# Attention unit in an in-order TensorE stream: pv, q and o products in four equal portions between the scores

**Profiler page.** One profiled execution on the slowest core, in us unless ns is written; L12 is line 12 of the kernel. 1 busy time (PEld: TensorE's weight loads), 2 busy tenths in 40 slices (PEclk: granted clock), 3 DMA queues, 4 the chain that ended last, 5 costly groups with the idle time before them and its releaser, 6 DMA issues.

```text
span 495.8 us, 8712 instructions
## 1 busy us (share of the span) xinstructions
PE 452.0 (91%) x2129; PEld 204.9 (41%) x2129; DVE 383.1 (77%) x842; ACT 279.6 (56%) x690; POOL 264.3 (53%) x326
## 2 busy tenths in 40 slices
PE   3799999989869999989999999999999999888894
PEld 1255555444324444434444434444444344333452
DVE  4976665456788788888877888888778888868786
ACT  1244453256567667766666676666766676655420
POOL 5733332234766666566666665665666656654300
PEclk9999999998989999999999999999999999989998
DMA  7961002003897888898988888788888886666502
GB/s 246 346 205 50 0 9 76 1 1 72 164 184 167 167 165 167 166 165 167 179 165 169 164 163 166 168 172 167 167 168 172 154 168 129 127 127 108 106 2 85
DMA packets 180518, 68.70 MB, mean 139 GB/s; under 512 B 167632, under 2 KB 167760, under 8 KB 180368
## 3 DMA queue, kind: packets, MB, share of 16 engines
q1 hardware_dynamic: 180496, 68.45, 64.4%
HBM read 26.22 MB, written 1.05 MB: 55 GB/s over the span
## 4 chain that ended last, share of the span: by engine, by line
PE 36%; issue 22%; DVE 18%; POOL 8%; ACT 7%; DMA 4%; SPq 2%; POOLq 1%; DVEq 1%; ACTq 0%
PE scores L325 7%; POOL rms L1161 5%; PE pv L445 5%; PE o_proj L461 4%; DVE stage L962 4%; PE scores L429 4%; PE o_proj L325 4%; PE pv L325 4%; DVE ring L956 3%; DMA ctx_mem<-stage 3%; DVE stage L787 3%; ACT squares L677 2%; PE q_proj L416 2%; DVE w_parts L787 2%; ACT stage L684 2%
## 5 line engine op out<-in xcount | busy, mean ns | idle before, releaser
L1201 POOL TENSOR_SCALAR stage<-ring,inv_total 128x512 f16<-128x512 f32 x128 | 96.0, 750 | 128.2 <-DVE inv_total L949 125.4
L689 ACT ACTIVATE ring<-ring,neg_max 128x512 f32<-128x512 f32 x128 | 91.6, 715 | 80.5 <-DVE neg_max L956 80.5
L962 DVE SCALAR_TENSOR_TENSOR stage<-ring,inv_wide,stage 128x512 f16<-128x512 f32 x128 | 110.8, 865 | 14.2 <-POOL stage L1201 13.8
L445 PE MATMUL pv<-ctx_mem,vals 128*128 128x512 f16 x384 | 94.1, 382 | 15.4 <-DMA ctx_mem<-stage 15.3
L429 PE MATMUL scores<-kT,qT 128*128 (+1 forms) x384 | 103.5, 382 | 2.1 <-DVE normed L807 2.1
L461 PE MATMUL o_proj<-w_parts,stage 128*128 128x512 f16 x384 | 89.7, 384 | 6.5 <-DVE acc L973 3.6
L956 DVE CUSTOM_DVE_ANT_0 ring<-scores,mask 128x512 f32<-128x512 f32 x128 | 86.5, 676 | 7.5 <-PE scores L429 7.5
L1146 POOL TENSOR_TENSOR w_parts<-stage,w_parts 128x512 f16<-128x512 f32 (+1 forms) x68 | 79.5, 1169 | 6.7 <-issue 1.0
L445 PEld LDWEIGHTS pv<-ctx_mem,vals 128*128 (+1 forms) x384 | 36.1, 98 | 66.5 <-issue 27.7
L1161 POOL TENSOR_TENSOR rms<-ss_eps,neg_half 128x4 f32<-128x4 f32 x48 | 59.4, 1237 | 4.0
L461 PEld LDWEIGHTS o_proj<-w_parts,stage 128*128 128x128 f16 x384 | 37.4, 99 | 53.6 <-DVE stage L787 7.1
(11 more groups left out here) (98 smaller groups left out, 501.4 us busy)
## 6 DMA issues: line engine op xcount, KB each, us to landing
stage<-in_wq SPq DMA_DIRECT2D x36, 256.0 KB, 3.5
stage<-in_wo SPq DMA_DIRECT2D x32, 256.0 KB, 3.6
stage<-in_wk SPq DMA_DIRECT2D x8, 256.0 KB, 6.2
ctx_mem<-stage SPq DMA_TRANSPOSE x128, 3.2
stage<-in_wv SPq DMA_DIRECT2D x4, 256.0 KB, 5.0
ring<-in_wv SPq DMA_DIRECT2D x4, 256.0 KB, 7.7
acc<-in_x SPq DMA_DIRECT2D x1, 1024.0 KB, 10.6
stage<-in_ctx SPq DMA_DIRECT2D x1, 1024.0 KB, 5.3
```

Of the source, the lines that this page charges most:

```text
L445: last = nc.tensor.matmul(PV[:], vals[:, a, b * TB + k, ds(g, 1), :].rearrange("p o d -> p (o d)"), pT[:, tt % 2, s, k], start=(k == 0 and ...
L689: nc.scalar.activation(ring[:, h], ring[:, h], ACT.Exp, bias=neg_max[:, h:h + 1], scale=-1.0, accum_out=total[:, h:h + 1]).then_inc(exp_re ...
L962: nc.vector.scalar_tensor_tensor(probs[:, h, LO], ring[:, h], inv_wide[:, h:h + 1], probs[:, h, HI], ALU.mult, ALU.subtract).then_inc(p_lo, 1)
L1201: nc.gpsimd.tensor_scalar(probs[:, h, HI], ring[:, h], inv_total[:, h:h + 1], P_SCALE, ALU.mult, ALU.mult).then_inc(p_hi, 1)
```

**Old kernel.**

| | before |
|---|---|
| median of the timed runs | 495.87 us |
| profiled execution, own time | 497.91 us |
| its span | 495.8 us |
| TensorE (PE) busy | 452.0 us, 91% |
| VectorE (DVE) busy | 383.1 us, 77% |
| ScalarE (ACT) busy | 279.6 us, 56% |
| GpSimd (POOL) busy | 264.3 us, 53% |
| mean granted TensorE clock | 0.986 |

**Reference program.**

```python
def rmsnorm(x, w, eps=1e-5):
    return w * (x * rsqrt(mean(x * x, axis=-1) + eps))

h = layernorm(x)                                   # (2, 256, 512)
q = (h @ q_proj_w.T).reshape(2, 256, 32, 128)      # 32 heads of 128
k = (ctx @ k_proj_w.T).reshape(2, 512, 8, 128)     # 8 heads
v = (ctx @ v_proj_w.T).reshape(2, 512, 8, 128)
q = rmsnorm(q, q_norm_w)
k = repeat(rmsnorm(k, k_norm_w), 4)                # each for 4 query heads
attn = softmax(q @ k.T / sqrt(128) + mask)         # per head, 256 x 512
x = x + (attn @ repeat(v, 4)).reshape(2, 256, 4096) @ o_proj_w.T

y = layernorm(x)
dots = softmax(y @ centroids.T / 0.1)              # 64 clusters
query_sel = any(dots > 0.01, axis=1)
row_sel = any(dots > 0.01, axis=0)[assignments]
out = x + where(query_sel & row_sel, y @ weight.T + bias, 0)
```

**Change tried.** In a unit before, TensorE runs, after the scores of slot 0, the second half of pv of unit u-2; after slot 1, all of q_proj; after slot 2, all of o_proj of unit u-3; after slot 3, the first half of pv of unit u-1. After the change the non-score work is nine matmuls behind each slot's scores: pv of u-2, key tiles 0 to 2; pv tile 3 and half of q_proj; the other half of q_proj and one head of o_proj of u-3; the other three heads of o_proj. The first half of pv thus starts one slot later, and both halves follow one another. VectorE's and GpSimd's work on q, the sums of squares (q_sum, inv_rms, q_norm), moves to other slots, q_low and the transpose of q one unit later in the count; attn_part, attn_low, add_out and four of the weight pieces move too. The last group keeps an order of its own.

```diff
-    Q_SPLIT = {(2, 2): 0, (3, 0): 1, (3, 2): 2, (0, 0): 3}
-    O_SPLIT = {(0, 2): 0, (1, 0): 1, (1, 2): 2, (2, 0): 3}
+    Q_SPLIT = {(2, 2): 0, (3, 1): 1, (3, 2): 2, (0, 1): 3}
+    O_SPLIT = {(0, 2): 0, (1, 1): 1, (1, 2): 2, (2, 1): 3}
...
# queue of the transposes (sync)
+                        if h == 0 and turns_q:
+                            turn_q(u + 1, (tt + 1) % TT, (tt + 1) % 2)
                         turn_probs(R * u + h, u, tt, h)
-                        if h == 1 and turns_q:
-                            turn_q(u + 2, (tt + 2) % TT, tt % 2)
...
# TensorE, in the loop over h, after scores(i, g, tt, h)
-                        if h == 0 and past(u, 2):
-                            pv(u - 2, *prev2, range(TB // 2, TB))
-                        if h == 1 and has_v:
-                            q_proj(v, (tt + 3) % TT, g + 1 if tt else g, (parity + 1) % 2 if tt else parity)
...
-                        elif h == 2 and past(u, 3):
-                            o_proj(u - 3, *prev3, parity if tt >= 3 else (parity + 1) % 2)
-                        if h == 3 and past(u, 1):
-                            pv(u - 1, *prev, range(0, TB // 2))
...
+                        elif h == 0:
+                            if past(u, 2):
+                                pv(u - 2, *prev2, range(0, 3))
+                        elif h == 1:
+                            if past(u, 2):
+                                pv(u - 2, *prev2, range(3, TB))
+                            q_proj(*q_args, range(0, C // 2))
+                        elif h == 2:
+                            q_proj(*q_args, range(C // 2, C))
+                            if past(u, 3):
+                                o_proj(u - 3, *prev3, o_parity, range(0, 1))
+                        elif past(u, 3):
+                            o_proj(u - 3, *prev3, o_parity, range(1, R))
...
# ScalarE
-                        if h == 1 and past(u, 2):
-                            attn_part(u - 2, tt % 2)
-                        if h == 2 and has_v:
+                        if h == 3 and has_v:
                             q_square(v, Q_BANK[tt % 2], (tt + 1) % 2)
...
                         exponentials(i, h)
...
+                        if h == 2 and past(u, 2) and not (last_group and tt >= 1):
+                            attn_part(u - 2, tt % 2)
...
-                        if h == 1 and turns_q:
+                        if h == 3 and norms_q:
                             q_high(v - 1, g, tt, tt % 2)
...
# VectorE, after mask_max(i, tt, h)
-                        if h == 1 and past(u, 2):
+                        elif h == 3 and past(u, 2):
                             attn_low(u - 2, tt % 2)
-                        if h == 2 and has_v:
-                            q_sum(v, (tt + 1) % 2)
...
+                        if h == 1 and past(u, 4) and not (last_group and tt >= 2):
+                            add_out(u - 4, tt)
...
-                        elif h == 3 and past(u, 3):
-                            add_out(u - 3, (tt + 1) % TT)
...
# VectorE, after p_low(i - 1) and inverse(i, h)
                         if h == 0 and turns_q:
+                            q_low(v - 2, (tt + 1) % 2)
+                        if h == 2 and norms_q:
                             q_norm(v - 1, tt % 2, Q_BANK[(tt + 1) % 2])
-                        if h == 2 and turns_q:
-                            q_low(v - 1, tt % 2)
+                        if h == 3 and has_v:
+                            q_sum(v, (tt + 1) % 2)
...
# GpSimd, after p_high(i, g, tt, h)
-                        if h == 3 and has_v:
-                            inv_rms((tt + 1) % 2, q_ss, q_eps, q_rms, v)
+                        if h == 0 and norms_q:
+                            inv_rms(tt % 2, q_ss, q_eps, q_rms, v - 1)
```

More of the change, by code:

```diff
@@ L294, in group @@
                     u = TT * g + tt
-                    turns_q = past(u, 1) and (not last_group or tt <= 1)
+                    turns_q = past(u, 2) and (not last_group or tt <= 2)
                     for h in range(R):
@@ L406, in _, with q_proj @@
             k_turn(T - 1, 0)
[L408 to L412, removed]
+            def q_proj(v, tt, q, parity, chunks):
+                if chunks[0] == 0:
+                    pe.wait_ge(q_normed, 3 if isinstance(v, int) and v == 3 else v - 1)
+                    if isinstance(v, int) and v == 4:
+                        pe.wait_ge(q_lo, 3)
+                for c in chunks:
                     if tt == 0:
@@ L417, in q_proj @@
                                                 start=(c == 0 and n == 0), stop=(c == C - 1 and n == 2))
-                last.then_inc(q_proj_done, 1)
+                if chunks[-1] == C - 1:
+                    last.then_inc(q_proj_done, 1)
             def scores(i, g, tt, h):
@@ L449, in pv, with o_proj @@
                     last.then_inc(pv_done, 1)
[L451 to L457, removed]
+            def o_proj(u, g, tt, parity, heads=range(R)):
+                if heads[0] == 0:
+                    pe.wait_ge(attn_lo, u + 1)
+                    if past(u, 1):
+                        pe.wait_ge(acc_added, u)
+                    elif u == 0:
+                        pe.wait_ge(v_lo, NK)
+                for h in heads:
                     if tt == 0:
@@ L462, in o_proj @@
                                                 start=(h == 0 and n == 0), stop=(h == R - 1 and n == 2))
-                last.then_inc(o_proj_done, 1)
+                if heads[-1] == R - 1:
+                    last.then_inc(o_proj_done, 1)
             def group(g, parity, first_group=False, last_group=False):
@@ L469, in group @@
                     v = u + 3
-                    has_v = not last_group or tt == 0
                     prev = (g, tt - 1) if tt >= 1 else (g - 1, TT - 1)
@@ L482, in group @@
                             first_q_turn(2)
+                            v_proj(T - 1, 0)
                         if first_group and (tt, h) == (0, 1):
                             k_turn(T - 1, 1)
-                        if first_group and (tt, h) == (0, 2):
-                            v_proj(T - 1, 0)
-                        if first_group and (tt, h) == (1, 1):
+                        if first_group and (tt, h) == (0, 3):
                             v_proj(T - 1, 1)
-                        if h == 0 and past(u, 2):
-                            pv(u - 2, *prev2, range(TB // 2, TB))
@@ L499, in group @@
-                        if h == 3 and past(u, 1):
-                            pv(u - 1, *prev, range(0, TB // 2))
+                        q_args = (v, (tt + 3) % TT, g + 1 if tt else g, (parity + 1) % 2 if tt else parity)
+                        o_parity = parity if tt >= 3 else (parity + 1) % 2
+                        if last_group and tt >= 1:
+                            if (tt, h) == (1, 0):
+                                pv(u - 2, *prev2, range(0, 3))
+                            if (tt, h) == (1, 1):
+                                pv(u - 2, *prev2, range(3, TB))
+                            if (tt, h) in ((1, 2), (2, 1)):
+                                o_proj(u - 3, *prev3, (parity + 1) % 2)
+                            if tt >= 2 and h == 0:
+                                pv(u - 2, *prev2, range(TB // 2, TB))
+                            if tt >= 2 and h == 2:
+                                o_proj(u - 2, *prev2, parity)
+                            if h == 3:
+                                pv(u - 1, *prev, range(0, TB // 2))
+                        elif h == 0:
+                            if past(u, 2):
+                                pv(u - 2, *prev2, range(0, 3))
+                        elif h == 1:
+                            if past(u, 2):
+                                pv(u - 2, *prev2, range(3, TB))
+                            q_proj(*q_args, range(0, C // 2))
[5 more added lines that the diff above has]
+                            o_proj(u - 3, *prev3, o_parity, range(1, R))
@@ L709, in group @@
                     has_v = not last_group or tt == 0
-                    turns_q = past(u, 1) and (not last_group or tt <= 1)
+                    norms_q = past(u, 1) and (not last_group or tt <= 1)
                     for h in range(R):
@@ L721, in group @@
                             w_scale(WO_STAGE, O_SPLIT[tt, h], wo_scaled)
-                        if h == 1 and past(u, 2):
-                            attn_part(u - 2, tt % 2)
-                        if h == 2 and has_v:
+                        if last_group and tt >= 1:
+                            if h == (2 if tt == 1 else 1):
+                                attn_part(u - 2, tt % 2)
+                        if h == 3 and has_v:
                             q_square(v, Q_BANK[tt % 2], (tt + 1) % 2)
@@ L730, in group @@
                         exponentials(i, h)
-                        if first_group and (tt, h) == (0, 2):
+                        if h == 2 and past(u, 2) and not (last_group and tt >= 1):
```

(36 more changed lines are left out.)

**Estimate beforehand.** TensorE was taken as the fullest engine, 95.43 of 100 us, with at most 15.3 us of idle to regain; about 13 taken, the edges and small new misses keeping the rest: 495.9 - 13 gives 483 us, range 478 to 492.

**Effect.** Run time went down by 3.8%.

The kernel after takes 476.93 us (median of 4 runs, 475.59 to 477.94) against 495.68 us before (4 runs): ratio 0.9619, 95% interval 0.9593 to 0.9644. That is 18.75 us less; 12.9 us less were predicted, with 478 us as the low end of the range.

The account below looks back on a forecast made before the run.

Parts of the forecast that it names:

- The direction: Whole kernel: faster by over 0.2% given 0.84, within 0.2% 0.05, slower 0.11.
- TensorE's wait for the transposes: Ahead of the first half of pv, between 126 and 440 us: 15.3 us of recurring wait, expected to mostly end.
- its waits for squares and root: VectorE in the units: 0.8 us each a unit, 13.9 of its 17.6 us of waits in the hundred, should mostly go.
- the slot of slack: pv starts one slot later: transposes get some 2.6 us more where they missed by about half a microsecond.
- Spacing the scores evenly: TensorE's units: the change spaces scores evenly, named among the means to end the waits; no size of its own.
- at most 15.3 us: TensorE's idle time over the stretch of units, the most the change could give back; about 13 us of it taken.
- The first units: Start of the units: their fill, with the last group and small new misses, keeps the rest of the 15.3 us.
- The last group: End of the kernel: half a pv more to catch up, six matmuls, an estimated cost of 1.3 us.
- The way to a slower kernel: TensorE waits for VectorE to empty pv's one bank: some 28 x 0.5 = 14 us on top, 510 us; slower 0.11.
- VectorE's 17.5 idle us in the hundred: VectorE in the units: its idle time, taken as evidence against the slower case of waiting for the pv bank.

**Why the prediction was wrong in its size and half right in its cause.**

**The main cause.** The gain comes from the moved query chain (squares, sum, root, normalization, halves and transpose of q, on VectorE, ScalarE, GpSimd and the DMA), not from TensorE's new order. With the query chain moved alone, and every matmul where it was, the kernel took 477.65 us, ratio 0.962 to before, as the whole change does (476.93 us, 0.962). With the whole change but the query chain put back it took 507.87 us, 12 us slower than before. Before, VectorE's instructions and its waits for ScalarE's squares, GpSimd's root and the high half of the probabilities filled every hundred microseconds (82.5 + 17.6): its fixed order was 10.95 us a unit, against 10.36 us of TensorE work. The moved chain took the waits for squares and root out (13.9 of the 17.6 us), VectorE fell under 10.36 us and began to wait for TensorE's scores (5.6 us in the hundred after, none before), and TensorE set the pace.

**What held.** The direction; that TensorE's wait for the transposes would end, as it did in units 4 to 31; that VectorE stood behind it, and that its waits for squares and root would go (the first is 6.4 us in nine waits, 0.7 us each, where the prediction said 0.8). In the profile after TensorE is busy for 100.00 of 100 us.

**The step that failed in the cause: the slot of slack.** The prediction first credited the later pv: the transposes missed by half a microsecond and would get 2.6 us more. With pv a slot later and nothing else moved, the kernel took 497.45 us, ratio 1.0015 to before (0.9997 to 1.0032). The half microsecond was not a fixed lateness, but the difference between two engines' times for a unit, and slack in one place is used up once: TensorE ran further ahead (VectorE started on a head's scores 4.7 us after TensorE had started them, where it had been 3.6) and then waited as before. Spacing the scores evenly was not needed either: the query chain with all of pv in one slot, and scores 0.65 to 3.24 us apart, ran its units at 10.39 us.

**The step that failed in the size: "at most 15.3 us", less something for the edges.** The bound was TensorE's idle time ahead of pv between 126 and 440 us, 10.7 us of it in units 4 to 27 and 4.5 us in units 0 to 3, and about 13 us of it were to come back. The medians differ by 18.75 us, the two profiled spans by 22.0. Three terms were mis-sized:

- The wait in units 4 to 27 was under-read: 10.7 us of idle time, where those units got 14.1 us shorter. A matmul of 512 columns is shown as 0.38 us while the next starts 0.216 us after it. So at each of the 19 waits some 0.16 us of the lost time hides under the last matmul's end: 10.7 + 19 x 0.16 = 13.7 us.
- The first units were booked as a small cost inside the bound. They became 3.1 us shorter, but not because TensorE waits less there: its idle times in units 0 to 3 add up to 7.8 us before and 8.1 us after, where one is new, for the transposed queries of unit 3. By estimate 1.3 of the 3.1 us are six matmuls of pv that now run behind the start of unit 4, as pv is a slot later (with that alone, units 0 to 3 took 1.8 us less and the stretch from unit 28 to the end 1.9 us more). Most of the rest is one stretch less at half the clock, as below.
- The last group was booked as a cost of 1.3 us and gave 4.0 us. The cost is real: with the query chain moved, the later pv made the stretch from unit 28 to the end 1.3 us longer (74.0 against 72.7 us). But the prediction left out TensorE's waits there for VectorE to add the output into acc, 3.6 us before and 0.3 after. With the query chain alone one such wait of 1.6 us was left and the stretch gave 3.6 us. That an engine which enters the last group less late also catches up sooner is a reading and was not tried by itself; nor was the last group's own new order.

The rows of TensorE's waits behind these: before, 150 to 420 us; before, 420 us to the end; after, whole span.

```profile
PE pv L445 <- DMA ctx_mem<-stage: 10.7, 19, 1.5
```

```profile
PE o_proj L461 <- DVE acc L973: 3.6, 2, 2.3
```

```profile
PE scores L431 <- DMA qT<-stage: 4.9, 1, 4.9
PE pv L447 <- DMA ctx_mem<-stage: 2.2, 1, 2.2
```

At both edges the clock belongs to the gain that the profiles show. Timeline of before, one o_proj in the middle of the units and one in the last group:

```profile
260.70 2.75 PE L461 MATMUL o_proj<-w_parts,stage 128*128 128x512 f16 x12
...
439.69 4.28 PE L461 MATMUL o_proj<-w_parts,stage 128*128 128x512 f16 x12 [2.31 <-DVE acc L973]
```

**The way to a slower kernel.** The prediction named it: TensorE waits ahead of the next pv for VectorE to empty the one bank, 510 us, if VectorE still lags. It is what happened once the query chain was put back into the kernel after: 20.1 us of that wait, 507.87 us. The condition was right: in that kernel VectorE started on the scores of slot 3, where it empties the bank, 2.86 us after TensorE, and the slots are 2.59 us apart. The moved query chain is what keeps it from coming true (1.06 us in the kernel after). But the prediction treated it as a wait of TensorE that makes the unit longer. In that run it too only followed from VectorE's own length, 80.0 us busy and 21.2 us waiting in the hundred, of which the wait for the squares was 0.4 us a unit longer than before. And VectorE's 17.5 idle us in the hundred did not speak against it, as the prediction had it: they were its 17.6 us of waits, so it had nothing to spare.

**Waits do not add.** Neither half of the query chain is enough. The normalization moved alone gave 486.80 us (10.65 us a unit): 7.5 us of waits went, but VectorE's busy time rose from 82.5 to 90.3. The sum of squares moved alone, behind the reciprocal, gave 490.52 us (10.75 us a unit): the 6.4 us of waits for the squares went and 4.4 us came back at the high half and at the exponential. ScalarE still ran the squares ahead of the exponential there, for which VectorE's reciprocal waits.

**Open.** What the four equal portions are worth over the old order, once the query chain is moved, is too small to tell here: the whole change has a ratio of 0.9619 (0.9593 to 0.9644), the query chain alone 0.9622 (0.9587 to 0.9656), each from a series of its own. The profiles show 10.36 against 10.42 us a unit, and VectorE 1.06 against 1.57 us behind TensorE's scores, so it is a steadier pace at the most. Which of the other moves (attn, acc, weight pieces, last group) does what was not tried.

**What to carry to other kernels.**

When an engine waits a little in every round for another that never waits for it, the other's fixed order is the round: add that engine's busy time to its waits for third engines in one window, and if the sum is the window, shorten that. (That it never waits for the first engine is part of the test: with the query chain moved the sum was still 97.7 of 100 us, but VectorE waited for scores.) A later slot for the waiting engine gives nothing in the long run. Take out the waits together and check the new places against what the other engines run there, and count a wait of pipelined matmuls by the gap between starts, not by the idle time alone. Before you explain a difference at the edges of a profile, look whether the two profiles have the same clock.

**What the runs showed of the hardware.**

VectorE's low half of the probabilities, which reads two operands in SBUF, took 0.74 us alone and up to 1.65 us when it started just after GpSimd's 1.16 us subtraction of a weight piece. The kernel after has it too: timelines of GpSimd and of VectorE there.

```profile
263.08 1.16 POOL L1173 TENSOR_TENSOR w_parts<-stage,w_parts 128x512 f16<-128x512 f32 x1
```

```profile
263.29 1.51 DVE L983 SCALAR_TENSOR_TENSOR stage<-ring,inv_wide,stage 128x512 f16<-128x512 f32 x1
```

46 of its 92 between 160 and 400 us took over 0.9 us, and VectorE was busy for 92.53 of 100 us; where only the query chain was moved it was 6 of 93, and 84.33 us. So the other moves of the change cost VectorE time that it had to spare, with 5.6 us of waits for scores left. The weight pieces' new slots are the likely ones, but no run moved them alone. In the kernel before, attn_low, which reads PSUM and one operand in SBUF, took 0.69 us beside the same GpSimd subtraction. The Trainium skill, "SBUF — State Buffer", section "Who interferes with whom", has a rule for both: a VectorE instruction with two SBUF inputs contends with a GpSimd instruction that reads SBUF, and the later one is blocked, while one with a single SBUF input isn't. By that rule the instruction above would end 0.74 us after GpSimd's end at 264.24, at 264.98; it ended at 264.80, so the trace agrees to within 0.2 us. Between 160 and 400 us all 46 slow ones of the kernel after ended 0.5 to 0.6 us after GpSimd's end, whether they had started 0.2 or 0.8 us after its start.
